# Ten parts of the attention weights, a table that shares elementwise work among three engines, and a folded sum in the linear attention

## The chip, the cores and the metric

The kernel runs on all 8 cores of one Trainium2 chip. Each core gets 2 of the 16 sequences and a copy of all weights; the cores don't exchange anything. The time is that of the slowest core in device microseconds, and the median over runs is what counts. Before the change the runs gave 214.58, 197.76 and 198.32 us, median 198.32.

## The reference

Each sequence is a matrix x of 256 tokens by 128. Four layers follow one another, each as `x = x + layernorm(f(layernorm(x)))`:

```python
# 1 attention: 16 heads of 64
q, k, v = split(x @ w_qkv);  dots = q k^T * 64**-0.5;  out = softmax(dots) v;  return out @ w_out + b_out
# 2 experts: one shared and 8 of which 2 are chosen per token, hidden 256
shared = (silu(x @ sw1) * (x @ sw2)) @ sw3;  routed = sum_e gate_e * ((silu(x @ ew1_e) * (x @ ew2_e)) @ ew3_e)
# 3 linear attention with decay: 16 heads of 8
KV = K (x) V;  g = sigmoid(x @ gw);  Gc = exp(cumsum(log g));  S = cumsum(KV * silu(K @ sw) / Gc) * Gc
return einsum(Q, S) @ Wo.T
# 4 experts: two shared and 16 of which 2 are chosen per token (in 2 of 4 groups), hidden 64, with biases
```

Everything is float32. The experts are computed densely for all tokens, and the gates are multiplied in.

## The kernel before

**Streams and stages.** The two sequences of a core are streams n = 0 and 1. The layers are stages 0 to 3, and stage s of stream n starts with a normalised `y(s, n)`, which TensorE (PE) transposes (L450) and which is split in two: ScalarE (ACT) writes `yT_hi` (L927), VectorE (DVE) `yT_lo`, the rest (L1525).

**Products in three parts.** A float32 product of weights and activations is made of three faster ones: high with high (L150), low weights with high (L151), high with low (L154), by the helper `product`. So each weight needs a high copy (a cast, mostly on ACT: L931, L943) and a low one (a subtraction: DVE L1582, L1594, GpSimd, called POOL, L1326, L1332, L1339). The attention weights are brought by five DMAs of the synchronising engine's queue (SP) and one of ACT's; the expert weights come later in nine chunks of 576 KB through three slots of the same buffer `raw`, each chunk cast at once and subtracted in three pieces of 384 columns.

**Attention.** 16 groups g, one for two heads of one stream: `project_qk(g)` (two products), ACT `qk_hi` L963, DVE `qk_lo` L1625, `scores(g)` (L476), for each head u DVE's maximum (`neg_max`, L1629), ACT's two exponentials with their row sums (L970), DVE's reciprocal (L1634), POOL's normalising (L1321, two instructions), PE's transposes (L495), ACT's copy of them out of PSUM (`pT`, L984), and after two heads the product with v (`mix`, L507), `o_hi` (ACT L990), `o_lo` (DVE L1638). The copies of v are ACT's too (L977).

**Experts.** 28 groups m of one or two experts: products up (`a` and `b`), silu on ACT (L1017, L1020), products on DVE (L1810, L1834; POOL L1361 in stage 3), high parts of h on ACT (L1031), low parts on POOL (L1354; some halves on DVE L1822), product down (L600, L608).

**Linear attention.** Per stream and half t of the tokens: projections, decay terms, DVE's and POOL's outer products `kv` (L1886, L1366), PE's running sums over tokens (`lin_state`, L641, 512 columns each), DVE's multiplication by the queries (`lin_attend`, L1896, two of 512 columns into `qs`), and PE's `lin_sum`: eight products with the identity (L649) that add the eight slices of `qs` up in PSUM. `lin_output` (L660) follows.

**Order.** Nothing is scheduled at run time. Each engine has its own list of calls, written out by hand-placed lines at the end of its part of the file, and runs it strictly in order; semaphores hold an instruction until its inputs are there. The table `HOMES` gives each PSUM tile its bank of eight. So a waiting instruction stops all that stands behind it on its engine.

## Time and profile before

| | before |
|---|---|
| runs | 214.58, 197.76, 198.32 us; median 198.32 |
| profiled execution | 197.18 us, slowest core's span 195.3 us |
| busy PE / DVE / ACT / POOL | 168.1 / 147.3 / 131.7 / 112.3 us |
| PE busy within 11 to 131.5 us | 118.9 of 120.5 us |
| first product on PE | 10.73 us on the slowest core |
| end of PE's work | 189.7 us; then 5.6 us of a last layernorm and the store |

The time of an execution is about 1.9 us more than the span of its slowest core. A busy share alone does not tell what bounds a stretch: an engine that is free in a third of a stage can still be the one that is waited for. So the stages are looked at one by one, first by the busy time of each engine, then by the start times of their instructions (the distance between two starts is what one costs when they follow closely; the duration overlaps with the next), then by the waits.

### The profile page before, as it was taken

What the parts mean: (1) busy time and instruction counts of PE and PEld (TensorE: products, weight loads), DVE (VectorE), ACT (ScalarE), POOL (GpSimd) and SP (SyncE); (2) the same over time, 40 slices, a digit from 0 to 9 for tenths busy, and PEclk for the clock granted to TensorE, in tenths of its full rate; (3) what the DMA queues carried; (4) which work ended last, traced back from release to release, by engine and by line L of the source; (5) the groups of instructions that cost most, each with busy time, mean ns of one, the idle gap of its engine ahead of it and who ended that gap; (6) DMA issues with size and microseconds to landing.
All of it is one profiled execution on the core that took longest, in us unless ns stands there. A gap on an engine that the chain in (4) does not pass through costs nothing. (4 is left out here: it accounts for less than half of the span.)

```text
span 195.3 us, 4061 instructions; the slowest of 8 cores (192.1 to 195.3 us)
## 1 busy us (share of the span) xinstructions
PE 168.1 (86%) x1318; PEld 143.7 (74%) x1318; DVE 147.3 (75%) x444; ACT 131.7 (67%) x339; POOL 112.3 (57%) x148
## 2 busy tenths in 40 slices
PE   0189999999999999999989999997799998685970
PEld 0078877787787876888989999983584987584960
DVE  1279956577457957779989969988779588997883
ACT  2148999999999999998635773950220269984530
POOL 1143647559978978852519697858135046459441
PEclk9999999999999999999999999999999999998797
DMA  5891500300523121240000000000000000000001
GB/s 92 199 335 48 216 2 8 117 0 2 144 103 93 43 109 12 112 120 3 5 0 3 0 0 0 3 0 2 0 3 0 0 0 3 3 0 0 0 5 54
DMA packets 3701, 8.98 MB, mean 46 GB/s; under 512 B 352, under 2 KB 1504, under 8 KB 3680
## 3 DMA queue, kind: packets, MB, share of 16 engines
q1 hardware_dynamic: 3392, 8.39, 14.3%
q10 hardware_dynamic: 288, 0.33, 1.0%
q8 instruction: 11, 0.18, 0.3%
q14 instruction: 10, 0.08, 0.1%
HBM read 8.45 MB, written 0.26 MB: 45 GB/s over the span
## 5 line engine op out<-in xcount | busy, mean ns | idle before, releaser
L1354 POOL TENSOR_TENSOR hw_lo<-h,hw_hi 128x512 fp32r<-128x512 f32 (+1 forms) x28 | 31.7, 1146 | 18.6 <-ACT hw_hi L1031 11.6
L1321 POOL TENSOR_SCALAR probs<-probs,inv_sum 128x256 f32<-128x256 f32 x64 | 29.7, 479 | 9.7 <-DVE inv_sum L1634 9.5
L970 ACT ACTIVATE probs<-bank,neg_max 128x256 f32<-128x256 f32 x64 | 32.3, 592 | 0.9 <-DVE neg_max L1629 0.9
L150 PE MATMUL bank<-yT_hi,up_hi 128*128 128x256 f32 x108 | 31.6, 292 | 0.8 <-DVE x L1539 0.4
L154 PE MATMUL bank<-yT_lo,up_hi 128*128 128x256 f32 x108 | 30.3, 280 | 0.0
L151 PE MATMUL bank<-yT_hi,up_lo 128*128 128x256 f32 x108 | 30.3, 280 | 0.0
L1629 DVE TENSOR_REDUCE neg_max<-bank 128x2 f32<-128x512 f32 x32 | 21.3, 680 | 3.6 <-PE bank L476 3.6
L1031 ACT ACTIVATE hw_hi<-h 128x512 fp32r<-128x512 f32 (+1 forms) x28 | 17.0, 614 | 9.1 <-PE bank L608 3.8
L150 PEld LDWEIGHTS bank<-yT_hi,up_hi 128*128 128x128 f32 x108 | 20.4, 189 | 1.5 <-DVE x L1539 0.6
L984 ACT ACTIVATE pT<-bank 128x512 f32<-128x512 f32 x32 | 21.3, 715 | 0.0
L970 ACT ACTIVATION_READ_ACCUMULATOR probs<-bank,neg_max 128x1 f32 x64 | 20.7, 327 | 0.0
L151 PEld LDWEIGHTS bank<-yT_hi,up_lo 128*128 128x128 f32 x108 | 20.4, 189 | 0.0
L154 PEld LDWEIGHTS bank<-yT_lo,up_hi 128*128 128x128 f32 x108 | 20.4, 189 | 0.0
L495 PE MATMUL bank<-const,probs 128*128 128x128 f32 x128 | 19.5, 278 | 0.0
L1834 DVE TENSOR_TENSOR h<-bank,h 128x512 f32<-128x512 f32 x24 | 16.2, 686 | 3.4 <-PE bank L578 2.5
L507 PE MATMUL bank<-pT,values 128*64 128x256 f32 x128 | 16.9, 390 | 0.3 <-issue 0.3
L495 PEld LDWEIGHTS bank<-const,probs 128*128 128x128 f32 x128 | 14.3, 141 | 3.5 <-issue 1.5
L1017 ACT ACTIVATE silu<-bank 128x512 f32<-128x512 f32 x18 | 10.7, 593 | 7.1 <-DVE h L1810 5.5
L600 PE MATMUL bank<-hw_hi,down_hi 128*128 128x256 f32 x54 | 15.1, 299 | 0.3 <-DVE h L1814 0.2
L927 ACT ACTIVATE yT_hi<-bank 128x256 fp32r<-128x256 f32 x8 | 3.4, 420 | 17.6 <-PE bank L450 17.6
L600 PE MATMUL bank<-hw_hi,down_lo 128*128 128x256 f32 x54 | 14.7, 291 | 0.0
L1339 POOL TENSOR_TENSOR up_lo<-raw,up_hi 128x384 fp32r<-128x384 f32 x12 | 12.1, 1020 | 3.7 <-ACT up_hi L943 3.7
(207 smaller groups left out, 503.5 us busy)
## 6 DMA issues: line engine op xcount, KB each, us to landing
raw<-in_w SPq DMA_DIRECT2D x9, 576.0 KB, 3.8
raw<-in_w_qkv SPq DMA_DIRECT2D x3, 256.0 KB, 8.0
raw<-in_w_qkv SPq DMA_DIRECT2D x1, 512.0 KB, 9.0
raw<-in_w_out SPq DMA_DIRECT2D x1, 512.0 KB, 8.8
small<-in_small SPq DMA_DIRECT2D x1, 431.0 KB, 9.1
const<-in_const SPq DMA_DIRECT2D x1, 269.0 KB, 9.1
x<-in_x SPq DMA_DIRECT2D x2, 128.0 KB, 6.4
raw<-in_w_qkv ACTq DMA_DIRECT2D x1, 256.0 KB, 6.5
```

Of the source, the lines that this page charges most:

```text
L150: pe.matmul(out, wh, xh, start=start, stop=False)
L151: pe.matmul(out, wl, xh, start=False, stop=False)
L154: return pe.matmul(out, wh, xl, start=False, stop=stop)
L495: ins = pe.transpose(b[:, j * N + q * P:j * N + (q + 1) * P], probs[:, u % 4, q * N + j * P:q * N + (j + 1) * P], ident)
L507: ins = pe.matmul(b[DH * head:DH * head + DH, 0:N], v, pT[:, (2 * g + head) % 4, j * N:(j + 1) * N], start=(j == 0), stop=(j == 1))
L600: pe.matmul(b, w[:, s, :], hi[:, i * N:(i + 1) * N], start=(s == 0 and w is down_w[layer][0]), stop=False)
L970: ins = act.activation(probs[:, u % 4, q * N:(q + 1) * N], at("score", u)[:, q * N:(q + 1) * N], ACT.Exp, bias=neg_max[:, u % 4, q:q + 1], ...
L984: act.activation(pT[:, u % 4, :], at("t", u)[:, :], ACT.Copy).then_inc(t_read, 1)
L1031: act.activation(h_w[m % W_RING][0][:, 0:w], h[m % H_RING][:, 0:w], ACT.Copy).then_inc(h_hi_done, 1)
L1321: ins = pool.tensor_scalar(v, v, inv_sum[:, u % 4, q:q + 1], 1.0, ALU.mult, ALU.mult)
L1354: pool.tensor_tensor(h_w[m % W_RING][1][:, cols], h[m % H_RING][:, cols], as32(h_w[m % W_RING][0][:, cols]), ALU.subtract)\
L1629: dve.tensor_reduce(neg_max[:, u % 4, :], at("score", u)[:, :].rearrange("p (q k) -> p q k", q=2), AX, ALU.max, negate=True).then_inc(max_ ...
```

## The change

**Ten parts.** The weights of attention are brought and split in ten parts: q and k of the first head pair (128 columns), the first half of v, q and k of pairs 1 to 3, the second half of v, the second halves of q and k, and two halves of the output weights (one DMA). SP's queue issues x of stream 0, parts 0, 2, 3, 4, 5, x of stream 1, parts 6 and 7, output weights, and the rest; ACT's queue the constants and part 1. Any part may be cast or subtracted on any of the engines.

**Later waits for low parts.** `product` can wait for the low weights and for the low activations ahead of the very product that needs them.

**Shared elementwise work.** `BY` says which engine does a given copy, cast or subtraction; without an entry `USUAL` does. For each kind and engine a semaphore counts (`made`, `ready`). By it DVE takes over from ACT 13 of the 32 copies `pT`, 2 of the 8 copies of v, 3 chunk casts, 5 high parts of h and 4 casts of weights; from POOL 4 of the 32 normalisations, 8 pieces of chunks, 11 low parts of h, and low parts of weights. POOL takes over from DVE 8 of the 9 pieces of the last three chunks.

**Folded sum.** `lin_fold` adds the upper half of `qs` to its lower half (512 columns) and again (256 columns), on POOL for three of the four (n, t) and on DVE for the last; `lin_sum` then needs 2 products instead of 8, and 48 PE instructions fall away.

**Order.** The lists of all engines and `HOMES` are written anew. A function `warm` (a product of zeros) is defined and called nowhere.

```diff
-def product(pe, out, w, x, start=True, stop=True, x_low=()):
+def product(pe, out, w, x, start=True, stop=True, w_low=(), x_low=(), w_last=False):
     (wh, wl), (xh, xl) = w, x
     pe.matmul(out, wh, xh, start=start, stop=False)
-    pe.matmul(out, wl, xh, start=False, stop=False)
-    for wait in x_low:
-        pe.wait_ge(*wait)
-    return pe.matmul(out, wh, xl, start=False, stop=stop)
+    steps = [(w_low, wl, xh), (x_low, wh, xl)]
+    for i, (waits, lhs, rhs) in enumerate(reversed(steps) if w_last else steps):
+        for wait in waits:
+            pe.wait_ge(*wait)
+        ins = pe.matmul(out, lhs, rhs, start=False, stop=(stop and i == 1))
+    return ins
...
+W_PARTS = [("q", slice(0, P)), ("k", slice(INNER, INNER + P)), ("v", slice(2 * INNER, 5 * INNER // 2)),
+           ("q", slice(P, INNER // 2)), ("k", slice(INNER + P, 3 * INNER // 2)), ("v", slice(5 * INNER // 2, 3 * INNER)),
+           ("q", slice(INNER // 2, INNER)), ("k", slice(3 * INNER // 2, 2 * INNER)),
+           ("o", slice(3 * INNER, 7 * INNER // 2)), ("o", slice(7 * INNER // 2, 4 * INNER))]
+FOLDED = 2
+BY = {("chunk", 0): "dve", ("chunk", 1): "dve", ("chunk", 4): "dve", ("fold", 3): "dve", ("h_hi", 1): "dve",
...
+USUAL = {"v": "act", "t": "act", "chunk": "act", "h_hi": "act", "h_lo": "pool", "probs": "pool", "piece": "pool",
+         "outer": "pool", "fold": "pool", "w_hi": "act", "w_lo": "pool"}
...
+        def engine_of(kind, k):
+            kind = {"half": "fold"}.get(kind, kind)
+            return BY.get((kind, k), "dve" if (kind, k) in DVE_FIRST else USUAL[kind])
+        def made(kind, k):
+            return shared[kind, engine_of(kind, k)]
+        def ready(kind, k):
+            e = engine_of(kind, k)
+            return shared[kind, e], sum(engine_of(kind, j) == e for j in range(k + 1))
...
             def project_qk(g):
                 n, p = divmod(g, PAIRS)
-                if p == 0:
-                    yT_wait(0, n)
-                if g in (0, PAIRS // 2):
-                    pe.wait_ge(qkw_lo_done, 1 if g == 0 else 4)
+                yT_wait(0, n)
                 b = take("qk", g, until=[(qk_lo_done, g + 1)])
                 rhs = [k[:, :] for k in yT[n]]
-                product(pe, b[:, 0:N], [k[:, p, :] for k in wq], rhs)
-                if g == 0:
-                    pe.wait_ge(qkw_lo_done, 2)
-                product(pe, b[:, N:], [k[:, p, :] for k in wk], rhs).then_inc(qk_done, 1)
+                part = (0, 1) if p == 0 else (3, 4) if p < PAIRS // 2 else (6, 7)
+                for i, w in enumerate((wq, wk)):
+                    weights_ready(*ready("w_hi", part[i]))
+                    ins = product(pe, b[:, i * N:(i + 1) * N], [k[:, p, :] for k in w], rhs, x_low=fresh(yT_low(0, n)),
+                                  w_low=fresh(ready("w_lo", part[i])), w_last=True)
+                ins.then_inc(qk_done, 1)
...
             def lin_sum(n, t):
-                pe.wait_ge(qs_done, 2 * (n * TT + t) + 2)
+                pe.wait_ge(*ready("fold", n * TT + t))
...
-                for k in range(LD):
+                for k in range(FOLDED):
...
+            def lin_fold(n, t):
+                pool.wait_ge(qs_done, 2 * (n * TT + t) + 2)
+                v = qs[n][:, t, :]
+                pool.tensor_tensor(v[:, 0:4 * P], v[:, 0:4 * P], v[:, 4 * P:], ALU.add).then_inc(made("half", n * TT + t), 1)
+                pool.wait_ge(*ready("half", n * TT + t))
+                pool.tensor_tensor(v[:, 0:2 * P], v[:, 0:2 * P], v[:, 2 * P:4 * P], ALU.add).then_inc(made("fold", n * TT + t), 1)
...
+            def t_copy(u):
+                dve.wait_ge(t_done, u + 1)
+                if u >= 4:
+                    dve.wait_ge(pv_done, u // 2 - 1)
+                dve.tensor_copy(pT[:, u % 4, :], at("t", u)[:, :]).then_inc(made("t", u), 1)
+            def split_chunk(j):
+                dve.wait_ge(chunk_loaded[j % SLOTS], 16 * (j // SLOTS + 1))
+                dve.tensor_copy(chunk_parts(j)[0], chunk_raw(j)).then_inc(made("chunk", j), 1)
```

**PE's first products.** Before, PE's program from the transposes of y(0, 0) on (wq and wk are the weights of q and k; `_hi` and `_lo` the two parts):

```order
L450 MATMUL bank4<-const,y 128x128 [waits y_ready,const_loaded]
L450 MATMUL bank4<-const,y 128x128
L150 MATMUL bank0<-yT0_hi,wq_hi 128x256 [waits qkw_lo_done,yT_lo_ready,yT_hi_ready]
L151 MATMUL bank0<-yT0_hi,wq_lo 128x256
L154 MATMUL bank0<-yT0_lo,wq_hi 128x256
L150 MATMUL bank0<-yT0_hi,wk_hi 128x256 [waits qkw_lo_done]
L151 MATMUL bank0<-yT0_hi,wk_lo 128x256
```

Now:

```order
L515 MATMUL bank1<-const,y 128x128 [waits y_ready,const_loaded]
L515 MATMUL bank1<-const,y 128x128
L175 MATMUL bank5<-yT0_hi,wq_hi 128x256 [waits w_hi_by_dve,yT_hi_ready]
L180 MATMUL bank5<-yT0_lo,wq_hi 128x256 [waits yT_lo_ready]
L180 MATMUL bank5<-yT0_hi,wq_lo 128x256 [waits w_lo_by_dve]
L175 MATMUL bank5<-yT0_hi,wk_hi 128x256 [waits w_hi_by_act]
L180 MATMUL bank5<-yT0_lo,wk_hi 128x256
L180 MATMUL bank5<-yT0_hi,wk_lo 128x256 [waits w_lo_by_dve]
L175 MATMUL bank6<-wv_hi,yT0_hi 128x512 [waits w_hi_by_dve]
L180 MATMUL bank6<-wv_hi,yT0_lo 128x512
L180 MATMUL bank6<-wv_lo,yT0_hi 128x512 [waits w_lo_by_dve]
L175 MATMUL bank3<-yT0_hi,wq_hi 128x256 [waits w_hi_by_act]
```

The first product no longer waits for a low part, a product of v and the next pair's projections stand ahead of the first scores, and each has a wait for its own part of the weights.

**DVE in the first half of attention.** Before, a stretch from the middle of stream 0's heads:

```order
L1634 RECIPROCAL inv_sum<-row_sum 128x2 [waits exp_done]
L1629 TENSOR_REDUCE neg_max<-bank5 128x2 [waits s_done]
L1634 RECIPROCAL inv_sum<-row_sum 128x2 [waits exp_done]
L1625 TENSOR_TENSOR qk0_lo<-bank4,qk0_hi 128x512 [waits qk_hi_done]
L1625 TENSOR_TENSOR qk1_lo<-bank6,qk1_hi 128x512 [waits qk_hi_done]
L1638 TENSOR_TENSOR o0_lo<-bank7,o0_hi 128x256 [waits o_hi_done]
L1629 TENSOR_REDUCE neg_max<-bank4 128x2 [waits s_done]
L1525 TENSOR_TENSOR yT1_lo<-bank2,yT1_hi 128x256 [waits yT_hi_ready]
L1629 TENSOR_REDUCE neg_max<-bank1 128x2 [waits s_done]
L1634 RECIPROCAL inv_sum<-row_sum 128x2 [waits exp_done]
L1638 TENSOR_TENSOR o1_lo<-bank0,o1_hi 128x256 [waits o_hi_done]
```

Now, from the cast of the first chunk of expert weights on (`up00` are expert weights, `pT` the copied transposes):

```order
L1943 CAST up00_hi<-raw 128x1152 [waits chunk_loaded0]
L1641 TENSOR_REDUCE neg_max<-bank7 128x2 [waits s_done]
L1939 COPY pT<-bank5 128x512 [waits t_done]
L1550 TENSOR_SCALAR y<-x,mean_var_y,rstd_y 128x128 [waits rstd_ready]
L1550 TENSOR_SCALAR y<-x,mean_var_y,rstd_y 128x128
L1622 COPY proj32<-small 128x384 [waits const_rest_loaded,small_loaded]
L1623 TENSOR_SCALAR proj32<-const,small 128x16
L1958 TENSOR_SCALAR probs<-probs,inv_sum 128x256 [waits inv_done]
L1958 TENSOR_SCALAR probs<-probs,inv_sum 128x256
L1943 CAST up00_hi<-raw 128x1152 [waits chunk_loaded1]
L1646 RECIPROCAL inv_sum<-row_sum 128x2 [waits exp_done]
L1641 TENSOR_REDUCE neg_max<-bank4 128x2 [waits s_done]
```

Among the maxima, low parts and reciprocals stand casts, copies and a normalisation that ACT and POOL did before; the cast waits for its chunk's DMA, and the maxima stand behind it.

**POOL in the linear attention.** Before, outer products and inverse deviations in turn (`kv`, `kw` and `qkvr` by stream):

```order
L1366 TENSOR_TENSOR kv0<-kw0,qkvr0 128x512 [waits kw_ready]
L1315 TENSOR_TENSOR rstd_branch<-var_eps,const 128x2 [waits var_ready]
L1366 TENSOR_TENSOR kv0<-kw0,qkvr0 128x512 [waits kw_ready]
L1315 TENSOR_TENSOR rstd_y<-var_eps,const 128x2 [waits var_ready]
L1366 TENSOR_TENSOR kv1<-kw1,qkvr1 128x512 [waits kw_ready]
L1315 TENSOR_TENSOR rstd_branch<-var_eps,const 128x2 [waits var_ready]
```

Now, from the second outer product of stream 0 on (`qs` are the running sums times the queries):

```order
L1401 TENSOR_TENSOR kv0<-kw0,qkvr0 128x512 [waits kw_ready]
L1351 TENSOR_TENSOR rstd_y<-var_eps,const 128x2 [waits var_ready]
L1406 TENSOR_TENSOR qs0<-qs0 128x512 [waits qs_done]
L1408 TENSOR_TENSOR qs0<-qs0 128x256 [waits half_by_pool]
L1406 TENSOR_TENSOR qs0<-qs0 128x512 [waits qs_done]
L1408 TENSOR_TENSOR qs0<-qs0 128x256 [waits half_by_pool]
L1401 TENSOR_TENSOR kv1<-kw1,qkvr1 128x512 [waits kw_ready]
L1351 TENSOR_TENSOR rstd_branch<-var_eps,const 128x2 [waits var_ready]
L1401 TENSOR_TENSOR kv1<-kw1,qkvr1 128x512 [waits kw_ready]
L1406 TENSOR_TENSOR qs1<-qs1 128x512 [waits qs_done]
```

The folds of stream 0 stand ahead of the outer products of stream 1, and the fold of (1, 0) behind them, ahead of the next inverse deviations.

## Rows read from the trace of the kernel before

**Rows 1.** The page: the span and the busy time of each engine.

```profile
span 195.3 us, 4061 instructions; the slowest of 8 cores (192.1 to 195.3 us)
...
PE 168.1 (86%) x1318; PEld 143.7 (74%) x1318; DVE 147.3 (75%) x444; ACT 131.7 (67%) x339; POOL 112.3 (57%) x148
```

**Rows 2.** Busy time by stretch, slowest core: stretch, length, engines with counts, clock, DMA.

```profile
11.00:58.00 47.00, 46.66 (x392) 38.03 (x391) 32.35 (x78) 44.01 (x135) 30.91 (x51) 1.00 0.28 93
58.00:91.00 33.00, 32.68 (x283) 26.17 (x282) 25.23 (x78) 32.82 (x91) 24.21 (x38) 1.00 0.24 73
131.50:155.50 24.00, 20.75 (x119) 14.94 (x120) 18.47 (x65) 3.83 (x13) 8.82 (x8) 1.00 0.00 1
155.50:190.00 34.50, 27.55 (x201) 25.21 (x200) 29.61 (x109) 23.84 (x52) 19.49 (x22) 0.95 0.01 2
```

**Rows 3.** The start on DVE: start, duration, instruction, [idle before, releaser].

```profile
3.91 0.49 DVE L1499 BATCH_NORM_STATS2 stats<-x 128x6 f32<-128x128 f32 x2 [3.91 <-DMA x<-in_x]
...
5.77 0.60 DVE L1519 TENSOR_SCALAR y<-x,mean_var_y,rstd_y 128x128 f32<-128x128 f32 x2 [0.88 <-POOL rstd_y L1315]
7.63 0.42 DVE L1525 TENSOR_TENSOR yT_lo<-bank,yT_hi 128x256 fp32r<-128x256 f32 x1 [1.26 <-ACT yT_hi L927]
9.89 0.69 DVE L1582 SCALAR_TENSOR_TENSOR wq_lo<-raw,wq_hi 128x512 fp32r<-128x512 f32 x1 [1.84 <-ACT wq_hi L931]
```

**Rows 4.** The start on ACT, same columns.

```profile
9.23 0.63 ACT L931 ACTIVATE wq_hi<-raw 128x512 fp32r<-128x512 f32 x1 [1.63 <-DMA raw<-in_w_qkv]
```

**Rows 5.** The start on PE, same columns.

```profile
10.73 0.55 PE L150 MATMUL bank<-yT_hi,wq_hi 128*128 128x256 f32 x1 [3.55 <-DVE wq_lo L1582]
...
15.22 0.41 PE L476 MATMUL bank<-qk_lo,qk_hi 64*128 64x256 f32 x2
...
15.85 0.28 PE L476 MATMUL bank<-qk_hi,qk_lo 64*128 64x256 f32 x2
```

**Rows 6.** DMA issues: queue, count, size each, median us from issue to landing.

```profile
raw<-in_w_qkv SPq DMA_DIRECT2D x3, 256.0 KB, 8.0
...
raw<-in_w_qkv ACTq DMA_DIRECT2D x1, 256.0 KB, 6.5
```

**Rows 7.** Groups of one shape: count, busy us, mean ns of one, idle before.

```profile
L1321 POOL TENSOR_SCALAR probs<-probs,inv_sum 128x256 f32<-128x256 f32 x64 | 29.7, 479 | 9.7 <-DVE inv_sum L1634 9.5
L1354 POOL TENSOR_TENSOR hw_lo<-h,hw_hi 128x512 fp32r<-128x512 f32 x19 | 24.7, 1318 | 15.1 <-ACT hw_hi L1031 8.8 <-DVE up_lo L1594 6.3
L984 ACT ACTIVATE pT<-bank 128x512 f32<-128x512 f32 x32 | 21.3, 715 | 0.0
L1629 DVE TENSOR_REDUCE neg_max<-bank 128x2 f32<-128x512 f32 x32 | 21.3, 680 | 3.6 <-PE bank L476 3.6
...
L1594 DVE TENSOR_TENSOR up_lo<-raw,up_hi 128x384 fp32r<-128x384 f32 x6 | 3.2, 554 | 0.4 <-ACT up_hi L943 0.4
...
L1587 DVE CAST wv_hi<-raw 128x1024 fp32r<-128x1024 f32 x1 | 0.7, 689 | 0.0
```

**Rows 8.** VectorE and GpSimd around 66 us: start, duration, instruction.

```profile
65.06 1.97 POOL L1339 TENSOR_TENSOR up_lo<-raw,up_hi 128x384 fp32r<-128x384 f32 x2
...
66.08 0.98 DVE L1508 TENSOR_SCALAR var_eps<-mean_var_y 128x2 f32<-128x2 f32 x1
...
66.97 0.68 DVE L1629 TENSOR_REDUCE neg_max<-bank 128x2 f32<-128x512 f32 x1
67.02 0.47 POOL L1321 TENSOR_SCALAR probs<-probs,inv_sum 128x256 f32<-128x256 f32 x1
```

**Rows 9.** VectorE around 23.5 us, same columns.

```profile
23.41 0.75 DVE L1519 TENSOR_SCALAR y<-x,mean_var_y,rstd_y 128x128 f32<-128x128 f32 x2
```

**Rows 10.** PE in the linear attention, same columns.

```profile
139.35 0.43 PE L150 MATMUL bank<-proj_hi,yT_hi 128*128 128x416 f32 x1 [0.98 <-ACT yT_hi L927]
...
150.36 1.95 PE L649 MATMUL bank<-const,qs 128*128 128x128 f32 x16
```

**Rows 11.** PE's waits: for whom, us in total, times, longest.

```profile
PE bank L549 <- DVE gate_b L1712: 2.2, 1, 2.2
```

More of the change, by code:

```diff
@@ L50 @@
 W_RING = 4
+DVE_FIRST = {("piece", k) for k in range(3 * CHUNKS0, 3 * (CHUNKS0 + CHUNKS1))} | {("w_lo", i) for i in (0, 1, 3, 4, 6, 7)}
 H_RING = 7
@@ L299, in build @@
         dve_step = sem("dve_step")
+        shared = {(kind, e): sem(f"{kind}_by_{e}") for kind, first in {**USUAL, "half": "pool"}.items() for e in (first, "dve")}
         ROUTE = {(0, 0): 0, (0, 1): 1, (1, 0): 2, (1, 1): 3}
@@ L312, in chunk_raw, with w_part, latest, over_raw @@
             return raw[:, j % SLOTS * CHUNK:(j % SLOTS + 1) * CHUNK]
+        def w_part(i, low):
+            which, cols = W_PARTS[i]
+            w = {"q": wq, "k": wk, "v": wv, "o": wo}[which][low]
+            c0 = cols.start % INNER
+            if which == "v":
+                dst = w[:, c0:c0 + cols.stop - cols.start]
+            else:
+                dst = w[:, c0 // P:(c0 + cols.stop - cols.start) // P, :].rearrange("p s n -> p (s n)")
+            return dst, cols, SCALE if which == "q" else 1.0, w_loaded[min(i, 8)], 16
+        def engine_of(kind, k):
[6 more added lines that the diff above has]
+            return shared[kind, e], sum(engine_of(kind, j) == e for j in range(k + 1))
+        def latest(kind, *ks):
+            return {made(kind, k).name: ready(kind, k) for k in sorted(ks)}.values()
+        def over_raw(i, m):
+            return latest("piece", *range(3 * CHUNKS0, 3 * CHUNKS0 + OVER_RAW[i][m])) if m < W_RING else ()
         def home(what, *key):
@@ L1307, in clear_gate_b @@
             def clear_gate_b():
-                pool.wait_ge(chunk1_lo_done, 3 * CHUNKS1)
+                for w in latest("piece", *range(3 * CHUNKS0, 3 * (CHUNKS0 + CHUNKS1))):
+                    pool.wait_ge(*w)
                 pool.memset(gate_b[:, :, :], 0.0).then_inc(gate_b_zeroed, 1)
@@ L1474, in _ @@
             h_lo(24)
-            h_lo(25)
             h_lo(26)
@@ new lines, in norm_probs, with chunk_piece @@
+            def norm_probs(u):
+                dve.wait_ge(inv_done, u + 1)
+                for q in range(2):
+                    v = probs[:, u % 4, q * N:(q + 1) * N]
+                    ins = dve.tensor_scalar(v, v, inv_sum[:, u % 4, q:q + 1], 1.0, ALU.mult, ALU.mult)
+                ins.then_inc(made("probs", u), 1)
+            def chunk_piece(k):
+                j, r = divmod(k, 3)
+                cols = slice(r * PIECE, (r + 1) * PIECE)
+                hi, lo = chunk_parts(j)
+                dve.wait_ge(*ready("chunk", j))
+                dve.tensor_tensor(lo[:, cols], chunk_raw(j)[:, cols], as32(hi[:, cols]), ALU.subtract)\
+                    .then_inc(made("piece", k), 1)
@@ L2004, in _ @@
+            qk_lo(14)
+            maxima(26)
+            qk_lo(15)
+            make_y(1, 0)
+            inverse_sums(26)
+            t_copy(23)
+            maxima(27)
+            chunk_piece(20)
+            o_lo(10)
+            yT_lo(1, 0)
+            route0_read(0)
+            top_values(0, 0)
+            t_copy(24)
+            o_lo(11)
             inverse_sums(27)
-            make_y(1, 0)
-            qk_lo(14)
-            o_lo(10)
             maxima(28)
-            split_proj()
+            t_copy(25)
@@ L2197, in _ @@
             shift_term(3, 1)
+            yT_lo(3, 1)
             shift_sum(3, 1)
@@ L2201, in _ @@
             top_indices(1, 0)
-            yT_lo(3, 1)
             top_places(1, 0)
```

1189 lines of the change are left out of this document (616 added, 573 removed), and 41 rows, old and new, of the table HOMES.

## Prediction

> **What bounds the kernel now.** I read the busy time by stretch first [rows 2], since the page's shares [rows 1] mix stages with different limits. From 11 to 58 us PE is busy 46.66 of 47 us and from 58 to 91 us 32.68 of 33: through all of attention PE itself is the bound. ACT is nearly as full there (44.01 and 32.82), but a full engine beside a full PE only sets the pace if PE waits for it, and PE has 0.66 us of gaps in 80. DVE has 14.65 us idle in the first of the two stretches and 7.77 in the second. The other stages are not PE's: in the linear attention (131.5 to 155.5) it has 3.25 us of gaps, in the last expert stage (155.5 to 190) 6.95, and 5.6 us after its end belong to the last layernorm.
>
> Then the start, by the starts on each engine. x is there at 3.91, y is made at 5.77, and `yT_lo` starts at 7.63, at once after `yT_hi` [rows 3]. The weights of q come only for the cast at 9.23 [rows 4], its low part starts at 9.89 [rows 3], and PE's first product waits for that until 10.73, after 3.55 us of nothing [rows 5]. Up to 15.4 us a product of 256 columns takes 0.41 us, from 15.8 on 0.28 [rows 5]; in starts that is one per 0.21 and one per 0.12 us. So PE's first 4.8 us of work run at about half speed.
>
> Last the places where an engine pays for another: a tiny DVE instruction (128x2) took 0.98 us while two pieces ran on POOL, and the maximum after it, which reads PSUM, took its usual 0.68 beside a normalisation on POOL [rows 7, 8].
>
> **The change part by part.**
>
> *Ten parts and later waits for low parts.* The first product needs part 0 (64 KB instead of 256) and no low part. The y chain then bounds it: `yT_hi` is there at 7.6 [rows 3]. DVE now has the cast of part 0 ahead of x's statistics, so a late part 0 delays y by 0 to 1.5 us: the first product comes at 7.7 to 9.3 instead of 10.73. But PE's second pair now waits for parts 3 and 4, which stand fifth and sixth among the transfers. The nearest rows give 6.5 to 8.0 us from issue to landing for 256 KB [rows 6]; with issues at about 2 us, and then a cast and a subtraction of 0.5 us each, PE gets to the second pair at 11.3 to 12.0, where it was at 12.15 before (six products of 0.21 after 10.73, and a little). By then it has done a v product (three of 512 columns, some 1.3 us at half speed) that came later before. Gain 1.3 plus 0.2 to 0.9, I take **−1.7**; ends −2.7 (the second pair doesn't wait, all of the 10.73 − 8.0 is kept) and −0.5 (parts 3 and 4 at 13). The half-speed stretch of 4.8 us stays: nothing stands ahead of the first product that would shorten it.
>
> *Copies and casts from ACT to DVE, pieces from POOL to DVE.* ACT loses 13 `pT` copies, 2 v copies and 3 chunk casts: by starts about 0.48, 0.48 and 1.05 us each, 10 us. In attention this gains nothing, since PE is full. DVE gets, ahead of the end of stream 0's attention (58 us): 7 `pT` and 2 v copies of 512 columns from PSUM, bounded by the maximum's 0.68 us, of which 0.60 from start to start [rows 7], 5.4 us; 3 casts of 1152 columns at 9/8 of 0.69 [rows 7], 2.3; 8 pieces at 0.55 [rows 7], 4.4; two normalising instructions at 0.3; 4 weight parts of 512 instead of 2 at the start's expense, 1.0. Sum 13.7 us, against 14.65 idle [rows 2]. So DVE is full without any waiting, and its idle time was not all to be had: it stood in small gaps before maxima and reciprocals.
>
> *What POOL costs DVE.* 17 of these instructions (8 pieces, 3 casts, 2 normalisings, 4 parts of weights) read SBUF alone. Of such the trace shows one at +0.8 us (0.98 against some 0.17) behind two pieces on POOL [rows 8] and two together at 0.75 instead of 0.60 beside normalisings [rows 9], 0.08 each. So the cost lies between 17 x 0.08 = 1.3 and 17 x 0.8 = 13.8 us. POOL is busy 30.91 of 47 [rows 2], nearly all in normalisings of 0.48 [rows 7]; an instruction that meets one halfway waits 0.24 in 0.66 of the cases: 2.7. I take 3, nearer to the second row since it is a normalising, as most will be. The Trainium skill (SBUF — State Buffer, Who interferes with whom) puts it as an exclusive lock: a DVE copy or cast within SBUF, or one with two SBUF inputs, and a POOL instruction shut each other out for a whole instruction, while a DVE instruction with a PSUM input goes free. The maximum's 0.68 beside POOL agrees with its second half; by its first half the sum would stand at the upper end wherever DVE meets a piece on POOL, and at the value taken where it meets a normalising.
>
> With 13.7 + 3 against 14.65, less 1.4 that back-to-back instructions overlap, DVE is 0.7 us over in 11 to 58, and about 1 more is lost where it comes late to a maximum or a reciprocal for which PE's next transposes wait: **+1.5**; ends −0.5 (no loss, and the gaps of 0.66 go) and +10 (13.8 of waits). From 58 to 91 another 4 to 7 us go to DVE (6 `pT`, low and high parts) against 7.77 idle: fits, 0 (to +1.5).
>
> *Low activations waited for later.* At 139.35 PE waits 0.98 for `yT_hi` [rows 10], and of that 0.4 is the low part behind it; the product there now starts 0.4 earlier: **−0.4** (0 to −0.8, since the same chain stands ahead of stage 3).
>
> *Folded sum.* A `lin_sum` of 16 instructions takes 1.95 us [rows 10]; 48 instructions fewer are 5.3 us of PE. But the stage has 3.25 us of PE idle and is a chain: scan, multiplication by queries, sum, out, layernorm, y. In it the eight products of one (n, t) take 0.9 us; now there come two additions, on POOL 1.3 [rows 7] and 0.8, on DVE 0.7 and 0.4, and then 0.2 of PE. Per fold on the chain that is +1.4 on POOL and +0.4 on DVE. PE's two pairs of sums stood in line with other work, so 2 to 3 us of that chain do come back, and the last fold, (1, 1), on which stream 1's end hangs, is DVE's. **−0.4**; ends −4 (PE's share of 5.3 less what idles) and +2.3 (two POOL folds on the chain, less what it saves).
>
> *POOL's folds ahead of stream 1's outer products.* The queries' products of stream 0 are done before the outer products of stream 1 are asked for; a fold ends at about the time of the next request: 0 (to +1.0, inside the ends above).
>
> *Last expert stage.* DVE is busy 29.61 of 34.5 [rows 2] and PE waits 2.2 us for its `gate_b` [rows 11]. DVE gets low parts of four groups (about 0.6 each, less the halves that it did), and POOL loses them, so fewer waits behind POOL: **0**, ends −1.5 and +1.6.
>
> Sum: −1.7 + 1.5 + 0 − 0.4 − 0.4 + 0 = −1.0. The profiled execution took 197.18 us (195.3 and 1.9 around it), so 196.2 on its terms. The two close runs (197.76, 198.32) lie 0.6 and 1.1 above the profiled one, and the median shown is the upper; I put the change's runs at a third of a us above the terms, **196.5**.
>
> **The rivals.**
>
> *B, DVE keeps up (faster).* If DVE's gaps are where the new work can go, attention costs nothing more and the whole earlier start is kept. For it: maxima, copies and pieces in the order are spread, and ACT, with 10 us freed, runs ahead, so what DVE waits for comes earlier. Against it: 13.7 against 14.65 us, without POOL. Then −2.3 at the start, −0.5, −0.4 and −1.5 of the fold: −4.7, about 192.8 in runs.
>
> *C, POOL holds DVE up (slower).* If each of the 17 waits for 0.55 us, two thirds of the upper row, that is 9.4 us in place of 3: attention costs 6.4 more, the sum is +5.4, and the runs stand at 202.9. It decides (2% slower, 202.3) from 0.52 us of mean wait on. For it: the 0.98 us row, and pieces and chunk casts that now run on both engines at the same time. Against it: the normalisings, most of POOL's work there, are 0.48 long, so all 17 would have to wait for a whole one. The Trainium skill's rule of the exclusive lock, above, is the reason that its chance isn't smaller.
>
> *D, the fold on the path (no change, but above before).* POOL's folds delay stream 1's scan: +1.5 instead of −0.4, 198.4.
>
> *E, the start doesn't move.* Parts 3 and 4 land no earlier than before's larger transfers and PE idles at half speed between its first and second pair. The start then gives −0.5 and the sum is +0.2: 197.7, no change. For it: all parts share the same DMA engines.
>
> **How the numbers follow.** Chances: the forecast with E 0.48, D 0.05, B 0.30, C 0.17. A measurement of this kernel can tell about 2% from no change, so faster is below 194.4 and slower above 202.3. B gives most of faster (a sixth of it ends above 194.4) and the forecast some 0.07 below: faster 0.32. C's middle lies a little beyond the other bound, and some of it within: slower 0.13. Same 0.55. For 8 in 10 the range reaches into both: from 191.8 (most of B) to 202.0 (the near half of C); the forecast's own range is 194.8 to 198.6.
>
> **What would show it.** Right: the first product near 8.5 with a gap before the second pair that ends near 11.7; DVE over 95% busy in what was 11 to 58, PE waiting there for DVE's maxima, copies or reciprocals for 1 to 2 us; PE 5 us less busy in the linear attention, but the stage hardly shorter. Wrong: PE without gaps in attention (B), DVE's casts and pieces over 1 us in the mean (C), PE waiting for a fold for over 1 us twice (D), the second pair not before 12.5 (E). Were ACT, and not PE, what attention waits for, the 10 us that leave it would show as a shorter attention stage, and the forecast would be too high.

## The result, and the profile after

The changed kernel takes **195.92 us** (median of 5 runs, 195.39 to 196.34), the kernel before 197.98 in the same comparison; the ratio is 0.991, with an interval of 0.988 to 0.994 (single runs that stand over 8% above their fellows, such as 214.58 of before here, are in none of the ratios). So it is about 1% faster, which is "no change" by the 2% that the prediction used. Forecast were 196.5 us and no change. The profiled execution took 196.34 us, the slowest of the five; the profiled execution of before, 197.18, was one of its quick ones. So the two profiles lie 0.8 us apart where the medians lie 2.1 apart, and the sums below explain the profiles.

The first place to look is where on the way the time was won and lost. Each column is the start of one PE instruction, as the median of the eight cores (us):

| | first product | y transposed, stage 2, stream 1 | out product of linear attention, stream 1 | y transposed, stage 3, stream 1 | gates, last experts, stream 0 | gates, stream 1 | PE's end | end |
|---|---|---|---|---|---|---|---|---|
| before | 9.19 | 136.87 | 154.06 | 160.37 | 165.79 | 177.13 | 188.31 | 193.98 |
| changed | 8.34 | 138.25 | 155.59 | 163.07 | 168.60 | 177.66 | 187.73 | 193.25 |
| difference | −0.85 | +1.38 | +1.53 | +2.70 | +2.81 | +0.53 | −0.58 | −0.73 |
| changed, once more (e11) | 8.18 | 138.01 | 154.84 | 161.11 | 166.74 | 175.80 | 185.87 | 191.41 |

The change loses 2.2 us between its first product and the second column, 1.4 more up to the gates of the last experts, and wins 2.3 from one gates column to the next and 1.1 behind it. The kernel's total hides these. The last line is the same kernel in another execution. It parts from the first in one place, the two columns in the middle, and the rows below show why.

The page of the changed kernel; the last line is the granted clock in 40 slices:

```profile
span 194.6 us, 3989 instructions; the slowest of 8 cores (190.5 to 194.6 us)
...
PEclk9999999999999999999999999999999859999996
```

Busy time by stretch (length; busy us and count of PE, weight loads, DVE, ACT, POOL; granted clock, DMA share, GB/s), which answers to [rows 2]:

```profile
11.00:58.00 47.00, 44.90 (x366) 34.78 (x365) 41.19 (x96) 41.94 (x127) 34.62 (x49) 1.00 0.44 135
58.00:91.00 33.00, 33.00 (x291) 27.14 (x292) 28.37 (x91) 27.36 (x83) 20.05 (x34) 1.00 0.06 19
131.50:155.50 24.00, 16.67 (x70) 9.86 (x68) 20.71 (x65) 3.72 (x12) 15.13 (x14) 0.97 0.00 1
155.50:190.00 34.50, 29.60 (x210) 27.28 (x209) 28.94 (x124) 23.99 (x53) 15.56 (x17) 0.92 0.00 1
```

In the first stretch PE now has 2.1 us of gaps where it had 0.3, and DVE is 88% busy. In the linear attention PE is busy 16.67 of 24 us, 4.1 less than before. At the end of that stage the granted clock falls to half, on this core from 153.9 to 160.8 us (slices 32 and 33). PE there, in order of time (start, us, instruction):

```profile
156.85 1.20 PE L724 MATMUL bank<-small,lin_oT 128*128 128x128 f32 x4
157.71 0.56 PE L175 MATMUL bank<-yT_hi,up_hi 128*128 128x256 f32 x1
158.06 0.41 PE L180 MATMUL bank<-yT_hi,up_lo 128*128 128x256 f32 x1
158.28 0.41 PE L180 MATMUL bank<-yT_lo,up_hi 128*128 128x256 f32 x1
```

A product of 256 columns starts 0.22 us behind the one before it, as in the kernel's first products (where the profile's clock column reads 1.00 all the same), and not 0.12: this is the lower of the two clock levels, 1.2 for 2.4 GHz. Five of the eight cores have it in this execution, two in that of e11.

The start on VectorE, which answers to [rows 3]:

```profile
5.34 0.23 DVE L1916 TENSOR_SCALAR wq_hi<-raw 128x128 fp32r<-128x128 f32 x1 [5.34 <-DMA raw<-in_w_qkv]
...
9.18 0.43 DVE L1914 CAST wv_hi<-raw 128x512 fp32r<-128x512 f32 x1 [1.17 <-DMA raw<-in_w_qkv]
...
9.72 0.42 DVE L1556 TENSOR_TENSOR yT_lo<-bank,yT_hi 128x256 fp32r<-128x256 f32 x1
```

And on PE, which answers to [rows 5]:

```profile
9.29 0.58 PE L175 MATMUL bank<-yT_hi,wq_hi 128*128 128x256 f32 x1 [0.47 <-ACT yT_hi L991]
10.19 0.58 PE L180 MATMUL bank<-yT_lo,wq_hi 128*128 128x256 f32 x1 [0.33 <-DVE yT_lo L1556]
...
12.28 0.63 PE L180 MATMUL bank<-wv_lo,yT_hi 128*128 128x512 f32 x1
12.71 0.41 PE L175 MATMUL bank<-yT_hi,wq_hi 128*128 128x256 f32 x1
...
14.31 0.28 PE L540 MATMUL bank<-qk_lo,qk_hi 64*128 64x256 f32 x2
```

The first product comes 1.44 us earlier than on the slowest core of before (10.73), but the second waits for `yT_lo`, which stands on DVE behind the cast of v's weights, and that waits 1.17 us for its transfer. The second pair starts at 12.71, without a gap: PE came to it late from the first v product, at half speed.

VectorE's groups of one shape (count, busy us, mean ns, idle before), for the terms on its new work; compare [rows 7]:

```profile
L1977 DVE TENSOR_TENSOR hw_lo<-h,hw_hi 128x512 fp32r<-128x512 f32 x8 | 5.5, 685 | 0.1
...
L1966 DVE TENSOR_TENSOR up_lo<-raw,up_hi 128x384 fp32r<-128x384 f32 x7 | 4.5, 646 | 0.2 <-ACT up_hi L1122 0.2
...
L1958 DVE TENSOR_SCALAR probs<-probs,inv_sum 128x256 f32<-128x256 f32 x8 | 2.4, 344 | 0.0
...
L1943 DVE CAST up_hi<-raw 128x1152 fp32r<-128x1152 f32 x2 | 1.5, 748 | 0.0
```

And POOL's normalisings, which took 479 ns in the mean before [rows 7]:

```profile
L1377 POOL TENSOR_SCALAR probs<-probs,inv_sum 128x256 f32<-128x256 f32 x56 | 29.1, 534 | 9.3 <-DVE inv_sum L1646 9.3
```

Their median is 478 as before; nine of the 56 took 546 to 1288 ns. Two places show who pays when the two engines meet. At 40.4 us POOL started first, and DVE's subtraction of 384 columns took 1.07 us instead of 0.55:

```profile
40.03 1.00 POOL L1385 TENSOR_TENSOR up_lo<-raw,up_hi 128x384 fp32r<-128x384 f32 x1
40.40 1.07 DVE L1966 TENSOR_TENSOR up_lo<-raw,up_hi 128x384 fp32r<-128x384 f32 x1
```

At 46.6 DVE started first and was as fast as ever, while POOL's two normalisings took 1.74 us instead of 0.96:

```profile
46.55 0.54 DVE L1966 TENSOR_TENSOR up_lo<-raw,up_hi 128x384 fp32r<-128x384 f32 x1
47.00 0.75 DVE L1943 CAST down_hi<-raw 128x1152 fp32r<-128x1152 f32 x1
46.73 1.74 POOL L1377 TENSOR_SCALAR probs<-probs,inv_sum 128x256 f32<-128x256 f32 x2 [0.37 <-DVE inv_sum L1646]
```

PE's waits (for whom: us in total, times, longest). The last is for the gates of stream 0; the wait for those of stream 1, `gate_b` in [rows 11], is gone:

```profile
PE bank L558 <- ACT probs L1018: 0.8, 1, 0.8
...
PE bank L540 <- DVE pT L1939: 0.4, 1, 0.4
...
PE bank L612 <- DVE gate L1724: 0.3, 1, 0.3
```

### The profile page after: what moved, and what is told of

Read it like the earlier page. It is cut to its first block and busy times, and to the rows that moved or that the text cites. A ratio compares the mean times of both kernels' runs of the same rounds, so it can differ in the third digit from the quotient of the medians.

```text
span 194.6 us, 3989 instructions; the slowest of 8 cores (190.5 to 194.6 us)
## 1 busy us (share of the span) xinstructions
PE 166.7 (86%) x1270; PEld 139.9 (72%) x1270; DVE 161.4 (83%) x494; ACT 120.0 (62%) x317; POOL 105.2 (54%) x136
## 5 line engine op out<-in xcount | busy, mean ns | idle before, releaser
L1018 ACT ACTIVATE probs<-bank,neg_max 128x256 f32<-128x256 f32 x64 | 29.9, 484 | 3.1 <-DVE neg_max L1641 2.8
L1396 POOL TENSOR_TENSOR hw_lo<-h,hw_hi 128x512 fp32r<-128x512 f32 (+1 forms) x17 | 19.0, 1126 | 16.9 <-ACT hw_hi L1131 12.3
L175 PEld LDWEIGHTS bank<-yT_hi,up_hi 128*128 128x128 f32 x108 | 21.1, 195 | 1.3 <-ACT yT_hi L991 0.8
L180 PEld LDWEIGHTS bank<-yT_hi,up_lo 128*128 128x128 f32 x108 | 21.1, 196 | 0.0
L180 PEld LDWEIGHTS bank<-yT_lo,up_hi 128*128 128x128 f32 x108 | 21.0, 194 | 0.0
L1131 ACT ACTIVATE hw_hi<-h 128x512 fp32r<-128x512 f32 (+1 forms) x23 | 13.9, 612 | 3.9 <-PE bank L671 2.3
L1365 POOL TENSOR_TENSOR h<-b_part,silu 128x512 f32<-128x512 f32 (+1 forms) x8 | 9.2, 1149 | 11.7 <-ACT b_part L1066 6.1
L663 PE MATMUL bank<-hw_hi,down_hi 128*128 128x256 f32 x54 | 14.5, 290 | 0.4 <-issue 0.4
L1351 POOL TENSOR_TENSOR rstd_y<-var_eps,const 128x2 f32<-128x2 f32 x8 | 6.8, 848 | 13.5 <-DVE var_eps L1539 13.5
L1351 POOL TENSOR_TENSOR rstd_branch<-var_eps,const 128x2 f32<-128x2 f32 x8 | 6.6, 829 | 13.3 <-DVE var_eps L1539 13.1
```

The source lines that it names most:

```text
L175: pe.matmul(out, wh, xh, start=start, stop=False)
L180: ins = pe.matmul(out, lhs, rhs, start=False, stop=(stop and i == 1))
L663: pe.matmul(b, w[:, s, :], hi[:, i * N:(i + 1) * N], start=(s == 0 and w is down_w[layer][0]), stop=False)
L1018: ins = act.activation(probs[:, u % 4, q * N:(q + 1) * N], at("score", u)[:, q * N:(q + 1) * N], ACT.Exp, bias=neg_max[:, u % 4, q:q + 1], ...
L1131: act.activation(h_w[m % W_RING][0][:, 0:w], h[m % H_RING][:, 0:w], ACT.Copy).then_inc(made("h_hi", m), 1)
L1351: pool.tensor_tensor(rstd[w][:, n, :], var_eps[:, n, :], c("minus_half"), ALU.pow).then_inc(rstd_ready, 1)
```

## The experiments

Each was compared with the kernel before on the same chip; its runs of before lay at 197.27 to 197.88 us in the median.

**e1, the eight products back.** No folds; `lin_sum` adds its eight pieces on PE again.

```diff
-FOLDED = 2
+FOLDED = LD
-                pe.wait_ge(*ready("fold", n * TT + t))
+                pe.wait_ge(qs_done, 2 * (n * TT + t) + 2)
```

> The changed kernel with the folded sum undone: lin_sum of eight products again, no lin_fold on POOL or DVE; all else as changed. Theory (clock): in the changed kernel PE is busy only 16.7 of 24 us in the linear attention and its granted clock then falls (steps of 0.21 instead of 0.12 us from 153.8 to 160.3 on six of eight cores), which costs about 2 us; with 48 products back PE is about 21 us busy there, the clock stays at full speed on all cores, y(2,1) to the last output products takes 17.2 us as before, and the runs stand at 194.3 (1.6 below the changed kernel's 195.9). Rival (PE's time): the fold is worth what it saves on the chain and the clock falls later instead, as in the kernel before around 179 us: 195.9 to 197.

Measured: 196.71 us, 0.997 (0.996 to 0.999). From the second column of the table to the third it takes 19.08 us, where the changed kernel needs 16.86 on the cores whose clock stays up. The clock is 0.99 on every core and the next step takes 5.87. So the fold is worth 2.2 us in this order of work, and costs part of it again behind. The expectation had the clock right and the fold wrong: it put the stage at 17.2 us, and its 194.3 was missed by 2.4. PE's share of the linear attention (columns as in the table by stretch):

```profile
131.50:155.50 24.00, 18.51 (x102) 12.59 (x101) 18.29 (x59) 3.36 (x12) 8.69 (x8) 1.00 0.00 1
```

**e2 and e12, fillers in the linear attention.** Products of 128 columns whose result nobody reads, 45 (e2) or 31 (e12) in eight places where PE waits there.

```diff
+            def fill(count):
+                b = take("fill", until=[])
+                for _ in range(count):
+                    pe.matmul(b[:, 0:P], ident, ident, start=True, stop=True)
...
+            fill(8)
             lin_state(0, 0, 0)
```

> The changed kernel with 45 products of the identity with itself (128 columns, 0.11 us each, into a bank that nobody reads) put in front of the eight waits of PE in the linear attention; the fold stays. Theory (clock): no step of 0.21 us after the linear attention on any core, the slowest core gains 2 us, runs at 193.9. Rival (something else than PE's idling lowers the clock): the dip stays on six cores, 195.9 or a little more, since fillers can delay PE's next instruction by up to 0.1 us each time.

> The changed kernel with the 31 identity products in the linear attention alone. Theory (the clock's fall behind the linear attention costs 1.8 us on the cores that have it and the slowest core usually does; the 45 products of the first try held PE up by 0.6 us): 1.2 to 1.8 us below the changed kernel of this call, y(2,1) to the output products 16.9 us and no core with steps of 0.21 us behind. Rival (the slowest core is mostly another one): under 0.6 us.

Measured: 195.09 us, 0.989 (0.987 to 0.991) and 194.14, 0.983 (0.980 to 0.986). No core's mean clock is below 0.989 in either, and the step behind the linear attention takes 5.85 us on all. With 45 some stand in the way (17.47 for 16.86 in the stage); with 31 none does (16.88). Against the same kernel without them on the same chip (e11, 194.99) 31 fillers save 0.9 us; the intervals of the two ratios just touch. That is less than the 1.2 to 1.8 expected, and e2's 193.9 was missed too; that the clock stays up was right in both.

**e3, a warm start.** Eight products of 256 columns of zeros (on the tile `gate`, which POOL has cleared), ahead of the first transposes.

```diff
+            warm(0)
...
+            warm(7)
             transpose_y(0, 0)
```

> The changed kernel with the eight products of zeros in front of the first transposes (256 columns, float32), which the change leaves out. Theory (PE bounds attention): PE's first 4.5 us run at half speed; at full speed they would take 2.2 less, but the second pair must wait for its weights (landed and split at 11.6 to 12.7), so 1 to 1.5 us reach the scores and all of that the end: runs at 194.4 to 194.9. Rival (attention is bound by the chain through DVE and ACT, and gives nothing back for an earlier PE): 195.6 to 196.0. If the products run into the transposes of y, later by up to 1 us.

Measured: 194.49 us, 0.986 (0.983 to 0.990). The first product starts no earlier (8.30), but from the third on the products start 0.12 us apart where nothing is waited for, as at the full clock, and the table's second column is at 137.09, 1.2 earlier. The time is as expected, though its interval overlaps that of the changed kernel.

**e5, a late start.** PE's first pair waits for the low part of part 3.

```diff
+                if g == 0:
+                    weights_ready(*ready("w_lo", 3))
```

> The changed kernel with its first product held until the low part of q for pairs 1 to 3 is there (about 10.8 to 11.8 us instead of 8.3): PE's first products all start later, nothing else is touched. Theory (PE bounds attention, so what its start gains reaches the end): PE reaches the second pair 1.7 to 2 us later and so does y(2,1), runs 1.5 to 2 us above the changed kernel, ratio to before 0.999 to 1.001. Rival (attention is bound by DVE's and ACT's chain, full with the shared work, and the early start is idle time saved for nothing): y(2,1) moves by under 0.5 us, ratio 0.991 to 0.993.

Measured: 196.84 us, 0.996 (0.994 to 0.998). The first product is at 10.48, 2.14 later, and the second column of the table at 139.97, 1.72 later. A shift of the start goes through attention at 80%, as expected; the ratio came out below the 0.999 to 1.001 expected. Both e3 and e5 also move the first scores, for which ACT and DVE wait, so alone they can't tell PE's pace from that of a chain through all three. The table by stretch can: PE is busy 44.90 of 47 and 33.00 of 33 us.

**e4, low parts of the last experts back on POOL.**

```diff
-      ("h_lo", 17): "dve", ("h_lo", 18): "dve", ("h_lo", 19): "dve", ("h_lo", 20): "dve", ("h_lo", 25): "dve",
+      ("h_lo", 17): "dve",
```

> The changed kernel with the low parts of the groups 18, 19, 20 and 25 back on POOL, at the places that they had before. Theory (POOL's long subtractions hold DVE's small routing instructions up): the way from the gates of stream 0 to those of stream 1 in the last expert stage, 11.3 us before and 9.1 in the changed kernel, goes back to 10.5 to 11.3, PE idles over 1.5 us in front of the gates, runs at 197.3 to 198. Rival (the new order of the calls made the gain): it stays at 9.1 to 9.6 us, runs at 195.9 to 196.3.

Measured: 197.95 us, 1.002 (1.001 to 1.004), as expected: the whole gain is gone. Stream 1's gates come 10.57 us behind stream 0's, not 9.06. VectorE's routing in e4 (start, us, instruction):

```profile
174.57 1.20 DVE L1804 TENSOR_SCALAR four<-four 128x8 f32<-128x8 f32 x1
175.81 1.21 DVE L1810 TENSOR_TENSOR logit<-logit,four 128x32 f32<-128x32 f32 x1
```

and POOL at that time:

```profile
174.46 1.29 POOL L1396 TENSOR_TENSOR hw_lo<-h,hw_hi 128x512 fp32r<-128x512 f32 x1
175.71 1.27 POOL L1365 TENSOR_TENSOR h<-b_part,silu 128x512 f32<-128x512 f32 x1
```

The same instructions in the changed kernel:

```profile
175.99 0.16 DVE L1800 TENSOR_SCALAR four<-four 128x8 f32<-128x8 f32 x1
176.18 0.19 DVE L1806 TENSOR_TENSOR logit<-logit,four 128x32 f32<-128x32 f32 x1
```

Both DVE instructions start 0.1 us after a POOL instruction of 1.3 and end with it. The second of these is not a low part but POOL's product `h`, which the changed kernel has too, but no longer beside these two. Next behind the two on DVE stands a product `h`, and PE goes on 0.1 us after its end:

```profile
176.94 0.68 DVE L1850 TENSOR_TENSOR h<-bank,h 128x512 f32<-128x512 f32 x1
177.72 0.36 PE L663 MATMUL bank<-hw_hi,down_hi 128*128 128x256 f32 x1 [1.93 <-issue]
```

PE has idled 1.93 us by then (the profile names no releaser); in the changed kernel this gap is 0.37, and ends 0.1 us after the same product. The kernel before has the same collisions on the way to PE's gates themselves, straight ahead of the wait of 2.2 us in [rows 11]:

```profile
175.49 1.26 DVE L1695 TENSOR_TENSOR hit<-hit 128x32 f32<-128x32 f32 x1
176.84 1.27 DVE L1712 TENSOR_TENSOR gate_b<-hit,probs_e 128x32 f32<-128x32 f32 x2
175.44 1.27 POOL L1361 TENSOR_TENSOR h<-b_part,silu 128x512 f32<-128x512 f32 x1 [2.18 <-ACT b_part L1039]
176.66 1.40 POOL L1354 TENSOR_TENSOR hw_lo<-h,hw_hi 128x256 fp32r<-128x256 f32 x2
```

In the changed kernel these two lines of DVE's take 0.19 and 0.28 us.

**e6, copies and casts back on ACT**, and **e9, the eight pieces back on POOL**: their entries leave the table, their calls move to the other engine's list.

```diff
-      ("t", 9): "dve", ("t", 13): "dve", ("t", 14): "dve", ("t", 17): "dve", ("t", 18): "dve", ("t", 23): "dve",
...
-      ("piece", 2): "dve", ("piece", 3): "dve", ("piece", 5): "dve", ("piece", 8): "dve", ("piece", 9): "dve",
```

> The changed kernel with the 13 copies of transposes, the 2 copies of v and the 3 casts of chunks back on ACT, between their neighbours there; DVE keeps pieces, normalisings and low parts. Theory (PE bounds attention, what leaves ACT is worth nothing, DVE's lateness costs about 1 us): the gaps of PE in attention go from 1.5 us to 0.5 and the kernel is 0 to 1 us faster than the changed one, ratio 0.986 to 0.991. Rival (ACT would bound attention without the sharing): ACT over 95% busy from 11 to 58 us, PE with 2 us and more of gaps behind ACT's copies, ratio 0.995 to 1.01.

> The changed kernel with the eight pieces of the first expert chunks back on POOL; casts and copies stay on DVE. Theory (DVE's lateness in attention is small, and POOL costs it about 0.1 us an instruction, so taking 4.5 us off DVE is worth little): PE's gaps in attention shrink by at most 0.5 us, POOL goes from 35 to 43 busy of 47 us and its normalisings come later, ratio to the changed kernel of this call 0.998 to 1.008. Rival (two SBUF inputs on DVE beside POOL cost about 0.5 us each, as the forecast's slower case had it): 3 to 4 us of waits go, the kernel is 1 to 2 us faster than the changed one.

Measured, e6: 207.72 us, 1.049 (1.046 to 1.053). PE waits for ACT's copies, its clock falls to 0.93 between 11 and 58 us, and yet ACT is busy only 38.11 of 47 there:

```profile
PE bank L172 <- ACT pT L1115: 4.0, 1, 4.0
```

So ACT isn't full in e6: single copies come late where they stand in its list, and a slower PE does the rest. It shows that this order needs the copies on DVE, not what ACT's relief would be worth in an order made for it. That stays open. Neither the theory nor the rival of the expectation came out.

Measured, e9: 198.05 us, 1.001 (0.999 to 1.004). The second column is at 140.66, 2.4 later. That is 1.016 of the changed kernel beside it (e11), worse than the theory's 1.008 and the opposite of the rival's gain. PE waits three times for a normalisation that POOL does late; POOL is 38.88 of 47 us busy there:

```profile
PE bank L557 <- POOL probs L1376: 2.0, 3, 0.9
```

**e8, the kernel before with the fold alone**: POOL folds (0,0), (0,1) and (1,0), DVE (1,1).

```diff
-                for k in range(LD):
+                for k in range(2):
...
+            lin_fold(1, 1)
```

> The kernel before with the fold alone: lin_fold on POOL for (0, 0), (0, 1), (1, 0) and on DVE for (1, 1), lin_sum of two products; no other part of the change. Theory (the fold shortens the chain by 2 us and makes the clock fall behind it): y(2,1) to the output products 15 to 16 us instead of 17.2 at full clock, then steps of 0.21 us at the start of the last experts that take 1 to 2 us back: ratio 0.994 to 1.0. Rival 1 (the fold's gain depends on nothing else, no dip): ratio 0.988 to 0.991. Rival 2 (POOL's folds delay the chain of stream 1, which in this order has no room): 1.003 to 1.01.

Measured: 201.7 us, 1.020 (1.017 to 1.023). The stage takes 19.67 us, where before needs 17.18, and PE waits for POOL's folds:

```profile
PE bank L650 <- POOL qs L1374: 3.5, 3, 1.3
```

The edit that wins 2.2 us in the new order loses 2.5 in the old one, which is worse than all three expected cases. Part of the 2.5 is the clock: on every core it falls inside the stage, for 3.4 us where the stage takes 19.1 to 19.3 and for 6.8 us or more where it takes 20.0 to 20.7. How much POOL's folds would cost at full clock isn't shown.

**e7 and e10, both warm and filled, and the start's order.** e7 has e3's eight products and e12's fillers. e10 has seven and the fillers, and on DVE x's statistics go ahead of the split of part 0, and `yT_lo` ahead of the cast of v's weights.

```diff
-            w_hi(0)
...
-            w_lo(0)
...
+            w_hi(0)
+            w_lo(0)
...
-            w_hi(2)
...
             yT_lo(0, 0)
+            w_hi(2)
```

> The changed kernel with both remedies for the clock: the eight products of zeros in front, and 31 identity products in the linear attention (8, 2, 5, 2, 2, 3, 5, 4 in front of the eight waits) instead of 45. Theory (the two losses are in different places and add): front 1.4 to 1.9 us, linear attention 1.3 on the cores that dip less 0.3 of delay: runs at 0.981 to 0.984 of before. Rival (the earlier start is lost to the wait of the later stages, or 31 products are too few): 0.986 as with the front alone.

> The changed kernel with seven products of zeros in front, the 31 identity products in the linear attention, and DVE's first calls in another order: statistics, then the cast of part 0, then y, and yT_lo ahead of the cast of v (before, the cast of part 0 stood ahead of the statistics and the cast of v ahead of yT_lo, each waiting for a DMA). Theory: y comes 0.5 to 1 us earlier and PE's second product no longer waits up to 0.85 us; attention is bound by PE, so 0.5 to 1.2 us more than with the front and the filling alone: 4.5 to 5.5 us below before, ratio 0.973 to 0.977. Rival (the next pair's weights are then what is waited for): 0.977 to 0.981.

Measured: 193.28 us, 0.979 (0.976 to 0.982), and **192.2 us, 0.977 (0.973 to 0.981)**, which beats both kernels. The intervals overlap, so the last edit of the order isn't shown to matter to the total; the start's work up to the second score is done at 14.97 in e10 and at 14.90 in e7 (medians of the cores). e7 is a little better than expected, and e10 lies where its theory and its rival meet. PE's start in e10 (core 2):

```profile
1.10 5.12 PE L506 MATMUL bank<-gate 128*128 128x256 f32 x14 [1.10 <-POOL gate L1360]
...
7.96 0.39 PE L175 MATMUL bank<-yT_hi,wq_hi 128*128 128x256 f32 x1 [0.47 <-ACT yT_hi L1011]
8.42 0.39 PE L180 MATMUL bank<-yT_lo,wq_hi 128*128 128x256 f32 x1
```

The second product now follows the first by 0.46 us on all cores, for 0.46 to 2.63 in the changed kernel (median 0.92). The stage of the linear attention in e7, filled:

```profile
131.50:155.50 24.00, 22.89 (x135) 17.07 (x136) 20.92 (x68) 4.00 (x13) 15.12 (x14) 1.00 0.00 1
```

**e11, the changed kernel once more**, beside e9, e10 and e12.

> The changed kernel as it is, run beside the others on the same chip, as their measure: ratio to before 0.988 to 0.994.

Measured: 194.99 us, 0.988 (0.985 to 0.990). The clock fell behind the linear attention on two cores and not five, and its end is 1.8 us earlier (last line of the table). On two others it fell for 3.4 us between 133 and 140 us, which cost them about 0.5 us up to stage 2.

## Why the prediction was right, and where its steps were not

The time came out 0.6 us below the forecast, but through misses that cancel. By its own steps:

- **Start, −1.7 forecast, between −0.4 and +0.5 measured.** The first product came within 7.7 to 9.3 on nearly all cores (7.65 to 9.29), as worked out. But the forecast counted from 10.73, the slowest core's, which was the latest of eight (8.71 to 10.73, median 9.19). And what follows was mis-sized: the second product came 0.9 later, where before it came 0.34 later (10.73 to 11.07), and there was no gap before the second pair, as PE was busy until 12.71 with products at half speed. The first four pairs, the first v product and the first two scores took 8.55 us from the first product on, before 7.55, on the two slowest cores, and were done at 17.84 where it was 18.28. In the median of the eight cores they were done at 17.07, before at 16.58: there the earlier start gained nothing.
- **Attention, +1.5 forecast, about +1 measured.** From the end of that work to stage 2 each core takes 121.2 us, 1.1 more than the median of before (0.9 between the medians of the table). PE's gaps on that way grew by the same 1.1, from 3.44 to 4.58 us, so PE still sets the pace. They are before probabilities and copies that come a little late, none of them in attention above 0.8 us. The size is nearly right, the reason only in part. DVE was to be over 95% busy and was 88%. POOL cost it not 3 us but about 0.8: a piece took 646 ns in the mean for 554 [rows 7]. Of the seven in that group one met a POOL subtraction (1.07 us) and one a normalising (0.73), and the rest took about 0.55; the casts took 0.75 us beside POOL and without it. So neither row was the price of each, and **rival C** fell. The rest of the collisions POOL paid, which the forecast did not price: 55 ns in the mean of 56 normalisings, 3.1 us, which PE hardly waited for.
- **POOL's relief in attention, worth nothing in the forecast.** e9 shows 2.4 us for the pieces in this order, where with them POOL's normalisings come late; it says nothing of the order of before. The forecast asked only what pieces cost on DVE.
- **Low activations and fold, −0.8 together.** From stage 2 to the out product: 16.86 instead of 17.18 on cores at full clock, −0.3; from there to y of stage 3 5.85 instead of 6.31, −0.5. The sum is as forecast, not its parts: the second is there without the fold too (e1, 5.87), and no run shows which edit made it. What the fold is worth lies between +2.5 (e8, the clock included) and −2.2 (e1), by the order around it. The sign of **D**, PE waiting for folds for over 1 us, shows in the old order and not in the new.
- **The clock, in no term.** The forecast said that PE gets emptier there and the stage hardly shorter, and stopped. At the end of the emptier stage the granted clock fell on five cores: 7.08 to 7.65 for 5.85 us up to stage 3, and 0.5 to 1.0 before; up to the last gates 2.1 to 2.5 us in all. e1, e2, e12 and e7 each keep PE busier there and the clock stays. The Trainium skill (TensorE: Matmul & The Clock Gate, A second HAM failure mode: psum-queue depth-cycling) tells of a PE that idles briefly but often between groups of products, whose clock then swings. The trace of this stage agrees: 7.3 us of gaps in 24, the longest 1.6, then 0.22 us a product.
- **Last expert stage, 0 forecast, −2.3 measured, and more behind it.** This is the largest miss. The term weighed DVE's new low parts against "fewer waits behind POOL" and let them cancel. A low part of 512 columns takes 0.685 us on DVE for 1.318 on POOL [rows 7], and POOL's long ones had held DVE's tiny routing instructions for over 1 us each (the rows of before and of e4). PE's wait for stream 1's gates, 2.2 us [rows 11], is gone. The Trainium skill (SBUF — State Buffer, Who interferes with whom) has the rule: a DVE instruction with two SBUF inputs, or in a two-port mode, and a POOL instruction that reads SBUF shut each other out for a whole instruction. e4's 1.20 and 1.21 agree, and so do the rows at 40.4 and 46.6 us: whoever starts second is held up by the other. Behind the gates PE's end came 1.4 us sooner in the median of the cores (10.08 instead of 11.52), about 1.0 of it because five cores of before had a fall of the clock there (11.52 to 11.89, 10.51 on the other three) that the changed kernel does not have. Where the other 0.4 comes from isn't shown.
- **B** was wrong on attention, yet 192.8 was to be had otherwise (e10). **E**, 197.7, foresaw the small gain at the start, but by late parts; its sign, the second pair not before 12.5, shows on two of eight cores (median 11.76, before 10.61), where `yT_lo` came late and the v product ran at half speed.

By the medians of the table, against the forecast: start +2.2, attention −0.6, from stage 2 to the gates of stream 0 +2.2 (mostly the clock), last stage and behind −3.4, the end −0.2. With the forecast's −1.0 that gives −0.8, and the two profiles differ by 0.7. That misses of this size left the total within 0.6 us is luck.

## What to carry to other kernels

Price a move between engines at both ends. Here the engine that was relieved gave more than the one loaded lost, because its long instructions stood in the way of tiny ones on a chain (e4). Where two engines shut each other out, ask which one starts first: the other pays. A saving on an engine that idles in a stage can lower its clock in the next, so cheap products in its gaps can pay (e12); and the same cut of work won 2.2 us or lost up to 2.5 by the order around it, so cost it in the order where it will stand. On an in-order engine put what waits for a transfer behind what the chain needs.
